# A field-pair product kernel: each slot pairs two new fields with eight old ones, and the first tile takes its fields two by two

## What was changed

`ORDER` and `plan` are rewritten. In every tile a cross or turned slot of group h now pairs two *new* fields (the a-th pair of fields of h) with all eight fields of an *old* group g; before, a cross slot paired two old fields with eight new ones, and a turned slot of group h, though it took two new fields too, stood among slots that needed all eight. Kinds and counts stay (12 turned, 12 cross, 4 first, 4 second), and so do the operations inside a slot. The kinds stand in another order: first and second now end each group, next to each other, and in groups 1 to 3 turned and cross slots alternate, with two cross slots next to each other at one place. For tiles from 1 on `TR_STEP`, `Z_STEP` and the layers' places stay.

```
-ORDER = ("first second",
-         "turned turned first turned second turned",
-         "cross turned first turned cross turned cross turned second cross",
-         "cross turned cross cross turned first cross cross turned cross cross turned second cross")
-TURNED_BLOCKS = {1: (0,), 2: (0,), 3: (0,)}
-CROSS_BLOCKS = {1: (), 2: (1,), 3: (1, 2)}
+         "turned0 cross0 turned0 turned0 first second",
+         "turned0 cross1 turned1 cross0 turned0 cross1 turned1 cross0 first second",
+         "cross0 turned1 cross2 turned0 cross1 turned2 cross0 turned1 cross2 cross0 turned1 cross2 first second")
+K_LEAD = 3
-TR_STEP_0 = (-1, 1, 4, 15)
...
+                kind, g, a = word[:-1], int(word[-1]), n // h
+                new, old = f[2 * a:2 * a + 2], [GF * g + x for x in range(GF)]
+                if kind == "cross":
+                    slots.append(((kind, g, h, a), [[(new[x], j) for j in old] for x in (0, 1)]))
+                else:
+                    slots.append(((kind, g, h, a), [[(i, j) for i in old[x::2] for j in new] for x in (0, 1)]))
...
+    STACKS = GROUPS * GS
+    UNITS = [[range(0, GS), *(range(x, x + 1) for x in range(GS, STACKS))]]
+    UNITS += [[range(GS * g, GS * g + GS) for g in range(GROUPS)]] * (TILES - 1)
+    for n, unit in enumerate(UNITS[0]):
+        g, a = unit[0] // GS, unit[0] % GS
+        uses.append((first_right[g] + g * a - 1, "tr", 0, n))
...
-            for s in range(first_right[1]):
+            for s in range(NS):
+                stack = GS * SLOTS[s][0][2] + SLOTS[s][0][3] - K_LEAD
+                if SLOTS[s][0][2] > 0 and (stack < 0 or SLOTS[s][0][2:] != SLOTS[s - 1][0][2:]):
+                    sp.wait_ge(gathered_0[max(0, stack)], 16 * 2)
                 load_k(s)
-            for g in range(1, GROUPS):
-                sp.wait_ge(gathered[0][g - 1], 16 * GF)
-                for s in range(first_right[g], last_right[g] + 1):
-                    load_k(s)
...
-                if s == first_left[g]:
-                    pe.wait_ge(bank_free, ordinal["tr", t, g] + 1)
-                if kind in ("first", "second"):
-                    pe.wait_ge(bank_free, ordinal["tr", t, h] + 1)
+                if t == 0 or s == first_right[h]:
+                    pe.wait_ge(bank_free, ordinal["tr", t, unit_of(t, GS * h + a)] + 1)
```

More of the change, by code:

```diff
@@ L140, in dlrm_tower, with unit_of @@
     evac_at = {NS * t + TURNED[-1] + SUM_LAG: t for t in range(TILES - 1)}
+    STACKS = GROUPS * GS
+    UNITS = [[range(0, GS), *(range(x, x + 1) for x in range(GS, STACKS))]]
+    UNITS += [[range(GS * g, GS * g + GS) for g in range(GROUPS)]] * (TILES - 1)
+    def unit_of(t, stack):
+        return next(n for n, unit in enumerate(UNITS[t]) if stack in unit)
     uses = []
-    for t in range(TILES):
+    for n, unit in enumerate(UNITS[0]):
+        g, a = unit[0] // GS, unit[0] % GS
+        uses.append((first_right[g] + g * a - 1, "tr", 0, n))
+    for t in range(1, TILES):
         for g in range(GROUPS):
-            uses.append((NS * t + (TR_STEP if t else TR_STEP_0)[g], "tr", t, g))
-        if t < TILES - 1:
-            uses.append((NS * (t + 1) + Z_STEP, "z", t, 0))
+            uses.append((NS * t + TR_STEP[g], "tr", t, g))
+    for t in range(TILES - 1):
+        uses.append((NS * (t + 1) + Z_STEP, "z", t, 0))
     for x, tiles in enumerate(MLPS[:-1]):
@@ L193, in dlrm_tower @@
         idx_rest = sem("idx_rest")
+        gathered_0 = [sem(f"gathered_0_{x}") for x in range(STACKS)]
         gathered = [[sem(f"gathered{u}_{g}") for g in range(GROUPS)] for u in range(2)]
@@ L317, in evacuate @@
                 if what == "tr":
[L318 removed]
+                    unit = UNITS[x][m]
+                    last = nc.scalar.activation(eT[:, x % 2, unit[0]:unit[-1] + 1, :],
+                                                psE[:, 0:len(unit) * P].rearrange("p (a b) -> p a b", b=P), ACT.Copy)
                 elif what == "z":
@@ L395, in multiply @@
                     return
-                if s == first_upright[h]:
-                    dve.wait_ge(gathered[u][h], 16 * GF * (t // 2 + 1))
+                if s == first_own[h]:
+                    if t == 0:
+                        for x in range(GS * h, GS * h + GS):
+                            dve.wait_ge(gathered_0[x], 16 * 2)
+                    else:
+                        dve.wait_ge(gathered[u][h], 16 * GF * ((t + 1) // 2))
                 before = upright_at[t, s] - SHARED_RING + 1
@@ L440, in _, with transpose_unit @@
         def _(pe):
-            def transpose_group(t, g):
-                pe.wait_ge(gathered[t % 2][g], 16 * GF * (t // 2 + 1))
-                for a in range(GS):
-                    f = GF * g + 2 * a
-                    last = nc.tensor.transpose(psE[:, a * P:(a + 1) * P], E[:, t % 2, f:f + 2, :].rearrange("p f h -> p (f h)"), ident[:, :])
+            def transpose_unit(t, n):
+                unit = UNITS[t][n]
+                if t > 0:
+                    pe.wait_ge(gathered[t % 2][n], 16 * GF * ((t + 1) // 2))
+                for at, x in enumerate(unit):
+                    f = 2 * x
+                    if t == 0:
+                        pe.wait_ge(gathered_0[x], 16 * 2)
+                    last = nc.tensor.transpose(psE[:, at * P:(at + 1) * P], E[:, t % 2, f:f + 2, :].rearrange("p f h -> p (f h)"), ident[:, :])
                 last.then_inc(bank_full, 1)
```

42 lines of the change are left out of this document (17 added, 25 removed).

## What the kernel has to compute

```
e = stack([tbl_f[ids[:, f]] for f in range(32)], axis=1)        # 2048 x 32 x 64, gathered rows
z[b, n] = sum_{h,e'} p[b, n, e'] * K[h, n, e'] * q[b, n, h]      # for each of the 496 pairs n = (i < j), p = e[:, i], q = e[:, j]
h = relu(concat([z, dense_ctx]) @ W_top1 + b_top1)               # 512 wide
h = relu(h @ W_top2 + b_top2)                                    # 256 wide
y = h @ W_top3                                                   # 2048 x 1
```

## Baseline

| | |
|---|---|
| time, median of 3 runs | 839.43 us (838.61 to 839.77) |
| profiled execution | 838.47 us, its span 836.7 us |
| mean granted TensorE clock | 0.988 |
| PE busy | 776.1 us, 93% |
| DVE busy | 735.4 us, 88% |
| ACT busy | 728.6 us, 87% |
| POOL busy | 488.3 us, 58% |
| chain that ended last | PE 52%, DVE 22%, ACT 11%, issue 10% |

### Its profile

How to read it: one execution, slowest core, us unless ns; L and a number is a source line. 1 busy time by engine, 2 the same in 40 slices (tenths; PEclk the granted TensorE clock), 3 DMA queues, 4 the chain that set the end, 5 groups by cost and what they waited for, 6 DMA issues and landing times.

```text
span 836.7 us, 22861 instructions
## 1 busy us (share of the span) xinstructions
PE 776.1 (93%) x7372; PEld 513.0 (61%) x7372; DVE 735.4 (88%) x963; ACT 728.6 (87%) x5664; POOL 488.3 (58%) x527
## 2 busy tenths in 40 slices
PE   2498989999999999999999999999999999999995
PEld 1455646666566656666576665666566665667664
DVE  1399999898998999899998989989898999989882
ACT  0389998898989999798988989889998989989794
POOL 7877776565665666556565666656565565653000
PEclk9699999999999999999999999999999999999998
DMA  4671111111111111111111111111111111100000
GB/s 116 208 237 29 29 27 27 20 25 22 25 22 22 26 22 25 22 22 26 23 26 20 23 25 24 24 20 26 22 25 25 20 25 23 26 20 16 1 2 0
DMA packets 27129, 28.62 MB, mean 34 GB/s; under 512 B 13562, under 2 KB 14595, under 8 KB 27011
## 3 DMA queue, kind: packets, MB, share of 16 engines
q0 software_dynamic: 16384, 16.81, 10.3%
q1 hardware_dynamic: 10626, 10.37, 4.0%
HBM read 27.14 MB, written 0.01 MB: 32 GB/s over the span
## 4 chain that ended last, share of the span: by engine, by line
PE 52%; DVE 22%; ACT 11%; issue 10%; POOL 3%; DMA 1%; DVEq 1%; POOLq 0%
PE T L511 17%; PE T L500 13%; PE psE L460 11%; ACT prod L343 10%; PE psZ L524 8%; DVE prod_t L392 7%; DVE z L423 5%; DVE prod L410 5%; POOL E L285 3%; DVE prod L415 2%; DVE prod L412 2%; PE psE L445 1%; DVE prod L416 1%; PE T L460 1%; PE psE L455 1%
## 5 line engine op out<-in xcount | busy, mean ns | idle before, releaser
L343 ACT ACTIVATE prod<-prod 128x64 f32<-128x64 f32 x2752 | 658.1, 245 | 8.8 <-DVE prod L410 4.9
L285 POOL DMA_INDIRECT E<-tbl,idx x512 | 483.1, 944 | 277.6 <-DVE prod_t L392 80.0
L343 ACT ACTIVATION_READ_ACCUMULATOR prod<-prod 128x1 f32 x2752 | 526.2, 191 | 0.0
L511 PE MATMUL T<-kst,eT 64*128 64x512 f32 (+5 forms) x1920 | 330.4, 459 | 23.7 <-DVE prod L410 9.1
L392 DVE TENSOR_TENSOR prod_t<-T,eT 128x1024 f32<-128x1024 f32 x192 | 233.1, 1214 | 51.5 <-PE T L500 51.5
L410 DVE TENSOR_TENSOR prod<-T,E 128x1024 f32<-128x1024 f32 x192 | 230.4, 1213 | 14.9 <-PE T L511 14.6
L511 PEld LDWEIGHTS T<-kst,eT 64*128 64x128 f32 x1920 | 170.6, 188 | 101.4 <-issue 56.8
L500 PEld LDWEIGHTS T<-eT,kst 64*128 64x128 f32 x3072 | 192.1, 189 | 61.1 <-issue 37.4
L500 PE MATMUL T<-eT,kst 64*128 64x128 f32 x3072 | 223.3, 285 | 1.3 <-DVE prod_t L392 1.1
L423 DVE TENSOR_REDUCE z<-prod 128x7 f32<-128x448 f32 (+1 forms) x320 | 185.7, 580 | 0.0
L524 PE MATMUL psZ<-prod_t,ones 128*32 128x256 f32 x1536 | 102.8, 385 | 0.0
(11 more groups left out here) (29 smaller groups left out, 127.7 us busy)
## 6 DMA issues: line engine op xcount, KB each, us to landing
E<-tbl,idx POOLq DMA_INDIRECT x512, 2.4
kst<-K_T SPq DMA_DIRECT2D x28, 256.0 KB, 5.2
w<-W_top SPq DMA_DIRECT2D x1, 1280.0 KB
kst<-K_T SPq DMA_DIRECT2D x4, 192.0 KB, 5.1
w<-W_top SPq DMA_DIRECT2D x1, 512.0 KB
z<-dense_ctx SPq DMA_DIRECT2D x16, 8.0 KB
idx<-ids SPq DMA_DIRECT2D x1, 240.0 KB, 6.2
y_out_dram<-y SPq DMA_DIRECT2D x7, 1.0 KB
```

The source lines that it names most:

```text
L285: nc.gpsimd.indirect_dma_start(out=E[:, u, f, :], out_offset=None, in_=tables[f], in_offset=bass.IndirectOffsetOnAxis(ap=idx[:, t, f:f + 1 ...
L343: last = nc.scalar.activation(x, x, ACT.Copy, accum_out=z[:, t % 2, Z_AT[s] + m:Z_AT[s] + m + 1])
L511: last = nc.tensor.matmul(T[:, s_ring(t, s), x * BANK + m * D:x * BANK + (m + w) * D], eT[rows, t % 2, i // 2, :], kst[rows, at + m * D:at ...
```

## Timing with the edit

The edit saved 1.1% of the run time.

The changed kernel takes 830.76 us (median of 4 runs, 828.11 to 831.06) against 839.48; the ratio is 0.9891, with a 95% interval of 0.9869 to 0.9912. The forecast was 831.2. The sum came out, but not its parts, as the starts of slot 0 on VectorE show. The first fence is VectorE's timeline after the change: slots 8, 18 and 21 of tile 0, and slot 0 of tiles 1 and 15.

What follows compares the result with a forecast made beforehand. Gathers bound the start, PE and VectorE alternate in the middle, ScalarE's sums bound the end. -7.6 + 3.9 - 4.2 - 0.2 = -8.1 from 838.47 gives 830.4, as a median 831.2; range 826.5 to 838.5.

Steps and rivals of the forecast that it cites:

- What bounds the start: Tile 0: transposes of groups 1 and 2 wait for gathers, PE idle 5.7 and 5.8 us, slots 5 to 7 held.
- I take the full clock from about 20 us on.: Tile 0: PE's gaps would be 0.5 to 2 us, so it runs at 2.4 GHz from about 20 us.
- the walk: Tile 0 stack by stack at unit prices: slot 8 at 31.7, slot 32 at 71.2; gain taken as 7.6 us.
- rival 1: Tile 0: PE stays at half clock through group 1, slot 8 comes 4.3 us later, time 835.5; chance 0.12.
- Slots 8 to 31: Tile 0: copies behind ScalarE's sums lose 2.7 us by slot 18, VectorE idles 2.1 later; gain 13.0 becomes 8.0.
- Rival 2: Tile 0: K loads between gathers slow them; all stacks 2 us later would give 833 to 835; chance 0.06.
- The floor by GpSimd's gathers: Tile 1: field 31 usable at 87.6, wanted at 90.7; no loss unless tile 0 gains over 11 us.
- Layer-2 tiles -0.7: Six tiles: PE -2.0, VectorE +1.1, the other exit 0.2 longer; sum -0.7 us each, -4.2 in all.
- Layer-1 tiles +0.55: Seven tiles: PE -0.1, VectorE from 13.9 to 14.5; sum +0.55 us each, +3.9 in all.
- The last tile -0.2: Last tile: PE -1.9 up to the end of slot 21, then ScalarE's sums and waits +1.7; sum -0.2 us.
- Rival 3: Tile ends, all 15 tiles: ScalarE's backlog makes VectorE or PE wait; at 1.2 us a tile 849; chance 0.11.

Runs made afterwards that it cites:

- warm: The changed kernel with matmuls of no use filling TensorE's gaps up to slot 5 of tile 0; 828.32 us (ratio 0.9861).
- tail_fill: The changed kernel with 28 matmuls of no use on TensorE while it waits for ScalarE's last sums; 829.25 us (ratio 0.9862).
- lead: The changed kernel with tile 0's transposes one slot earlier in group 2 and two slots earlier in group 3; 826.58 us (ratio 0.9846).
- order_alone: The changed kernel with tile 0's transposes and copies again by whole groups, K loads still stack by stack; 832.06 us (ratio 0.9913).
- pairing_alone: order_alone with the old order of kinds, so only the new pairing of fields stays; 840.51 us (ratio 1.0016).
- joined: The changed kernel with transposes earlier in tile 0 and group 2's after slot 7 in tile 1, group 3's first and second inside, 20 end fillers; 815.82 us.
- k_by_group: order_alone with the K loads let go by whole groups, as in the kernel before; 831.13 us in one run.

## Afterwards

### Why the prediction was right, point by point, and where it was not

- *What bounds the start: gathers, and a wait that holds slots 5 to 7.* Right; the two waits of over 5 us are gone, and slot 8 comes 8.2 us earlier.
- *"I take the full clock from about 20 us on."* Wrong. The clock was half while F and S of group 0 ran (3.55 us for both), at full for slot 2, and half again from about 24 to 33 us, though no gap was over 0.83 us. Slot 8 came at 36.51, 4.8 later than the walk says. This was rival 1 (chance 0.12), priced at 4.3, and it happened, except for slot 2. It is not shown to be the whole 4.8: in `warm`, with full clock up to slot 3, slot 8 still came at 35.70, after stack 6 had come late and the clock had fallen behind that wait. The Trainium skill's section that the prediction named (TensorE: Matmul & The Clock Gate, "A second HAM failure mode: psum-queue depth-cycling") has the case, short pauses that bring the clock down; here the trace agrees, with 0.50 granted from 24 us on.
- *Slots 8 to 31.* The walk lost 5.0 us of the gain there (13.0 to 8.0); measured were 7.1 (8.2 to 1.15). The mechanism is the one described, and the wait for stack 13 stood at slot 21 as forecast: VectorE idle for 2.67 us, 2.1 forecast. What the walk lacked is that the wait brings the clock down: slots 8 to 18 took 16.7 us (16.4 in the walk), slots 21 to 31 17.8 (16.7), and 19.3 in `tail_fill`. `lead` shows that the loss was the placing of the copies: with it, slot 0 of tile 1 comes at 71.35.
- *Arrival.* Rival 2 is partly real: with the new K loads stack 11 was transposed 1.8 us later than the walk's 36.6 (in `order_alone`). In the changed kernel no such wait stood on TensorE beyond the first transposes. But `warm` shows that this was the clock's doing: with full clock TensorE waited 2.02 us for stack 6. So rivals 1 and 2 lie behind one another, and taking away the first brings out the second.
- *The floor by GpSimd's gathers "takes nothing unless tile 0 gains over 11 us".* Wrong where it counts. It was worked out for group 3 of tile 1; the transposes of group 2, after slot 4, come under it first. In the changed kernel they don't yet; in `lead`, with 7.9 us gained, they cost 3.8 us in tile 1.
- *Layer-2 tiles -0.7.* The sign was right, the term too small (-1.4), and the way it was put down to is not the one that binds. `order_alone` and `pairing_alone` give the gain to the order of kinds. The forecast had the chain enter TensorE at slot 7 and leave it at slot 19 or 23. In the trace it enters at slot 6 and leaves after slot 12 (below). By the prediction's own prices this way makes 46.5 us: 11.7 on TensorE, read from the chain, and 34.8 for VectorE's slots 12 to 35. So the ways over 19 and 23, priced at 47.15 and 47.35, are in truth no longer than the measured 46.65; how long they are, no run shows.
- *Layer-1 tiles +0.55.* Measured +0.1. The exit at slot 27 is where VectorE's last wait is, but TensorE is entered at slot 6, not 7. The parts as written (14.5 - 13.9 - 0.1) make 0.5. Why the rest is missing is not shown; prices rounded to a tenth over 30 slots can hide as much.
- *The last tile -0.2.* Measured +1.3. ScalarE's sums end 56.2 us after slot 0 of tile 15, 55.95 before, so that term was off by 0.5. The other 1.0 is in the 40 records (6.66 before, 7.65 after), that is in the clock, which the term had left out. As these records took 6.07 to 7.65 us in seven profiled runs with the same idle time, this 1.0 is not shown to come from the change.
- *Rival 3, ScalarE's backlog at the tile's end.* Did not happen; the chain of waits below shows ScalarE's sums level with VectorE, and layer-1 tiles grew by 0.1 us only.
- So the total was right to 0.4 us by luck, because errors met: the start gained 6.4 us less than forecast, the tiles in the middle 7.4 more (-7.7 against -0.3), and the end cost 1.5 more. That is 0.5 us less gain than the forecast in the span, -7.6 against -8.1. (The forecast's last step is also 0.2 off: 830.4 and 1.0 make 831.4, not 831.2.)

The chain of waits in a layer-2 tile of the changed kernel, to be held against rows 5: TensorE carries it from 374.61 to slot 12 only, then VectorE, then ScalarE level with it.

```profile
374.61 2.22 PE T L528 x17
...
385.23 1.12 PE T L517 x16
...
392.08 4.41 ACT prod L354 x36
396.48 0.36 ACT h2T L338
396.84 5.97 ACT prod L354 x50
```

### What to carry to other kernels

A transfer or copy that is made fine-grained helps only if each of its small steps also stands early enough in every in-order queue that it passes. Here transposes two slots earlier gave back what the new start had lost (830.76 to 826.58), and the next group-wise wait, in tile 1, then took its share. When one stage is shortened, look in the next tile for the same wait. And where three engines are busy for nine tenths, as here, look at the order of unlike steps: it repeats in every tile. Here two slots of group 3 put elsewhere gave 0.83 us in each of seven tiles, since a slot that is dear for one engine went into the stretch that another engine sets.

### What the runs showed of the hardware

- TensorE fell to 1.2 GHz between 23 and 24 us while it was busy for more than half of the time (1.17 of 2.00 us from 22 to 24), with gaps of 0.83 us and less ahead of it since 14 us. In `lead` and `joined` the four matmul groups from 21 to 31 us took 2.08 us each, their half-clock length, while the clock column of the profile says 1.00: there the duration is the safer reading.
- After 5.71 us of idle at the end, 40 records of 128 columns took 6.07 to 7.65 us in seven profiled runs; with TensorE kept busy 4.70. In `tail_fill` the fillers ran on until 0.8 us after the last sum they were to bridge (815.2 to 816.05), and the end was still 2.8 us shorter.
- Gathers landed later where loads of 256 KB were spread between them: group 2's fields let the matmuls start at 38.80 in `order_alone` and at 37.13 in `k_by_group`, in one profiled run each. Stack 6 in `warm`, its second gather issued at 20.63, was transposed only at 25.49, 4.9 us later; in the kernel before it was 2.5 us for field 15 (23.10 to 25.63).
